# Graph attention and mixture-of-experts block: routing six tiles behind the projection, one chain of shared steps, and a new order of the last additions

## The chip, the cores and the metric

One core of one Trainium2 chip runs the kernel. The metric is the device time of one execution in microseconds (us); lower is better.

## The reference

`x` has 2048 rows of 512 values. What is computed, cut to what matters:

```python
x = x + gnn(layernorm(x), adj, ...)     # 16 heads of masked attention, then hidden @ W_out + b_out, elu
x = x + ffn(layernorm(x), ...)          # shared expert plus 2 of 16 routed experts per row

shared = silu(x @ shared_w_gate.T) * (x @ shared_w_up.T) @ shared_w_down.T   # hidden width 1408
shared = shared * sigmoid(x @ shared_gate_w.T)
probs = softmax(x @ gate_w.T); rw, sel = top_k(probs, 2); rw = rw / rw.sum(-1)
gu = einsum('nd,edf->nef', x, w_gate_up); g, h = split(gu, 2)                # width 256 each
out = einsum('nef,efd,ne->nd', silu(g) * h, w_down, combine) + shared
```

## The kernel before, in words

Matrix products are made of float16 parts: each operand is split into a high and a low part (ScalarE writes the high one, VectorE the low one), and three products of parts stand for one float32 product. The kernel has three stages on one core, and each engine has its own instruction stream; semaphores order them.

**Attention** (heads 0 to 15) ends near 478 us and is not touched by the change, but for the bias operand that is prepared in it.

**Output projection** (`output_projection`) works on 16 tiles of 128 rows. For tile t TensorE makes twelve matmuls into `p_y` (L1001) and two more that add the bias, one for its high and one for its low part (L1004). ScalarE reads `p_y` twice (L1024, L1025), makes an exponential (L1027), and, two tiles behind, the high part of the normalised rows (L1034). VectorE makes the elu (L1061), adds x (L1068), gathers moments (L1072, L1076, L1080; a power on GpSimd L1055), normalises (L1085), and two tiles behind makes the low part of the rows (L1091). SyncE then issues a transposing DMA of the rows into `x_parts` (L973) and a plain one to DRAM (L976). Both count on `rows_done`, a semaphore per row buffer; there are four buffers (`ROWS`), and ScalarE waits on it before it overwrites one (L1032 to L1034). `route(t)` on TensorE (L989, twelve small matmuls into `p_l`) makes the router's logits of tile t; it waits for `rows_done` of that tile and stands `ROUTE_LAG` = 4 tiles behind the projection in TensorE's order. The last four routes stand behind the first shared steps (`LATE_ROUTES`). Meanwhile SyncE loads the first four of eleven pieces of the shared weights (`load_shared`, 768 KB each), and ScalarE and VectorE split them after the tiles in `SPLIT_AFTER` and `LOW_SPLIT_AFTER`.

**Feed-forward** (`feed_forward`). The rows are in 8 blocks of 256 (two tiles). In each block the shared expert has 11 pieces (`FC`): step G f makes gate and up (24 matmuls, L1411 into `p_gate_up`), ScalarE makes silu (L1554), VectorE the product in two parts (`hidden_layer`, L1693, L1694, L1697), step D f adds piece f of the down product to `p_down` (6 matmuls, L1435). The order of a block is G0, G1, D0, G2, D1 ... G10, D9, D10, and only then does VectorE add both tiles of `p_down` to x (L1758, semaphore `added`); D0 of a block waits for `added` of the block before. `places` spreads these 22 steps over 30 places of a block. In block 0 VectorE also splits the remaining shared weights (`split_shared`, L1664, two pieces ahead of their use) and does the routing (`best`, `lowest`, `count_tiles`, `lay_out_slots`, `shares`); in block 1 it lays out the rows of the experts' tiles (`rows`, `mark`). Blocks 2 to 5 carry 10 expert tiles (slots) each beside the shared steps: gate-up (L1411 into `p_expert_gate_up`), down, and the loads of the experts' weights. In blocks 6 and 7 GpSimd gathers the experts' results into 12 buffers (L1401), and VectorE adds the two results of a tile to x (`add_results`, L1681) at the steps named in `SUM_TILES`; the last two tiles are added after the last shared step. SyncE saves each tile (L1338).

Of the kernel before, what the change touches and what calls it, by code (L numbers as in the profile page):

```python
# [5 lines left out]
P = 128  # L6
# [23 lines left out]
ROUTE_LAG = 4  # L30
HIGH_LAG = 2
SPLIT_AFTER = [3, 5, 7, 9]
# [20 lines left out]
LATE_ROUTES = [0, 0, 1, 1]  # L53
BEST_AT, RANKS_AT, EXPS_AT, COUNT_AT = 2, 6, 6, 8
SHARES_AT = 10
MARK_FROM = 2
# [5 lines left out]
    FEW: {(BLOCKS - 2 + (f + 4) // FC, (f + 4) % FC): [f] for f in range(14)},  # L62
# [67 lines left out]
def attention_operands(nc, ctx, sem, io, dram, keep, ident):  # L130
# [88 lines left out]
    def gpsimd(pool):  # L219
# [19 lines left out]
        pool_step.settle(pool, pool.memset(keep["pass_row"][0:1, :], 1.0))  # L239
# [302 lines left out]
def attention_heads(nc, ctx, sem, io, dram, keep, save_rest, find_empty, fill_empty):  # L542
# [91 lines left out]
    def scalar(act):  # L634
# [23 lines left out]
        def split_out():  # L658
# [3 lines left out]
            act.activation(keep["bias"][:, 0, :], keep["b_raw"][:], ACT.Copy, scale=WS).then_inc(out_high, 1)  # L662
# [31 lines left out]
    def vector(dve):  # L694
# [100 lines left out]
        for h in range(H):  # L795
# [4 lines left out]
            for j in range(T):  # L800
# [13 lines left out]
                if h == 1 and j == LOW_AT + 1:  # L814
                    split_out(0, keep["wo"][:, 1], keep["w_out_raw"][:], keep["wo"][:, 0])
                    split_out(1, keep["bias"][:, 1, :], keep["b_raw"][:], keep["bias"][:, 0, :])
                    split_out(2, keep["wr"][1][:], keep["wr_raw"][:], keep["wr"][0][:])
# [113 lines left out]
def output_projection(nc, ctx, sem, io, dram, keep):  # L931
# [25 lines left out]
    def sync(sp):  # L957
# [11 lines left out]
        load_shared(0)  # L969
        for t in range(T):  # L970
# [10 lines left out]
            if t in (1, 3, 5):  # L981
                load_shared((t + 1) // 2)
# [11 lines left out]
    def tensor(pe):  # L994
        def project(t):
# [129 lines left out]
def feed_forward(nc, ctx, sem, io, dram, keep, out, route, save_logits, roots):  # L1125
# [117 lines left out]
    def back(f):  # L1243

        return 2 if f >= 2 else (1 if f == 0 else 3)
# [27 lines left out]
    def places(i):  # L1273

        count = 3 * PER_BLOCK
# [3 lines left out]

    def row_of(t):  # L1280
        return flat(x1[:, bass.ds(t, 1), :])

    def sync(sp):
# [121 lines left out]
    def tensor(pe):  # L1405
# [9 lines left out]
        def step(i, kind, f):  # L1415
            u = i * FC + f
            q = f % 2
            if kind == "G":
                if isinstance(i, int) and i == 0:
                    pe.wait_ge(w_low_ready, f + 1)  # L1420

                wait_from(pe, act_ready, u + (1 - back(f)))
                for part in range(2):
                    mm = three(p_gu[q][:, part * BLK:(part + 1) * BLK], KC,
                               lambda a, c: w_sh[a][:, f, part, c * P:(c + 1) * P],
                               lambda b, c: x_parts[:, b, c, bass.ds(i * BLK, BLK)])
                mm.then_inc(gated, 1)
            else:
# [8 lines left out]
                mm.then_inc(downed, 1)  # L1437
# [50 lines left out]
        def body(i, used=SLOTS):  # L1488
            for k, r, now in places(i):
# [7 lines left out]
                if now:  # L1497
                    step(i, *now)
# [429 lines left out]
```

## Time and profile before

| | us |
|---|---|
| median of 3 runs | 1096.05 (1094.54 to 1098.07) |
| the profiled execution | 1094.98 |
| its span, first to last instruction | 1093.2 |
| TensorE busy | 1037.5 (95%) |
| VectorE busy | 849.8 (78%) |
| ScalarE busy | 688.7 (63%) |
| mean granted TensorE clock | 0.987 |

The profile is one execution. A busy TensorE is not necessarily TensorE at its peak, and the end of a matmul group in the timeline is modelled: its successor can start a little before it. Idle time of an engine costs something only where the chain to the end runs through it.

### The profile page before, as it was taken

Reading aid. Unit: us, or ns where it says so; the run is one execution under the profiler, and the core shown is the slowest. Engines: PE = TensorE matmul, PEld = TensorE weight load, DVE = VectorE, ACT = ScalarE, POOL = GpSimd, SP = SyncE. Lnnn points to the kernel's source line nnn. Section 1 sums busy time; section 2 is a strip of 40 time slices with the busy share of each in tenths; the row PEclk is TensorE's granted clock in tenths of the full one; section 3 lists DMA queues with packets and bytes.
Section 4 is the critical chain, followed back from the end, with each engine's and each line's share of the span. In section 5 each row is a group of like instructions: output and inputs, shape, how many; then the busy total and the mean of one; then the engine's idle time right before and its main releaser. Section 6 shows DMA issues by size and latency. Waiting matters only on the chain.

```text
span 1093.2 us, 33872 instructions
## 1 busy us (share of the span) xinstructions
PE 1037.5 (95%) x14620; PEld 868.6 (79%) x14620; DVE 849.8 (78%) x1457; ACT 688.7 (63%) x728; POOL 119.2 (11%) x179
## 2 busy tenths in 40 slices
PE   4998989999999999998889999999999999999997
PEld 4866989999999999973466777878778777876775
DVE  5759799999999999967878756677667667674664
ACT  3739799999999999945533035565555565553000
POOL 4000000000000000011100012111211211210730
PEclk9989999999999999998999999999999999999999
DMA  9960112131131113139571227777777777777851
GB/s 257 108 154 1 42 41 102 58 80 41 42 80 54 67 42 79 42 69 276 126 242 50 99 80 246 254 238 243 244 231 233 239 242 248 253 239 241 247 177 39
DMA packets 97894, 159.66 MB, mean 146 GB/s; under 512 B 38720, under 2 KB 38720, under 8 KB 95680
## 3 DMA queue, kind: packets, MB, share of 16 engines
q1 hardware_dynamic: 89520, 133.88, 38.1%
q0 software_dynamic: 8224, 23.60, 10.1%
q8 instruction: 117, 1.92, 0.7%
q14 instruction: 33, 0.27, 0.1%
HBM read 140.55 MB, written 21.10 MB: 148 GB/s over the span
## 4 chain that ended last, share of the span: by engine, by line
PE 64%; DVE 17%; ACT 10%; issue 5%; DMA 2%; SPq 1%; DVEq 0%
PE p_gate_up L1411 20%; PE p_expert_gate_up L1411 10%; PE p_down L1435 9%; ACT over L674 7%; PE acc_later L883 5%; PE p_expert_down L1411 5%; PE acc_later L886 3%; DVE own L784 3%; DVE pick L806 3%; PE p_y L1001 2%; PE p_b L265 2%; PE p_x_turned L1445 2%; DVE pick L811 2%; PE acc_first L883 2%; DMA xn_rows<-rows 1%
## 5 line engine op out<-in xcount | busy, mean ns | idle before, releaser
L674 ACT ACTIVATE over<-a_row,neg_b 128x2048 int8<-128x2048 f32 x172 | 332.4, 1998 | 0.0
L1411 PE MATMUL p_gate_up<-x_parts,w_shared_parts 128*128 128x256 f16 x2112 | 245.7, 273 | 2.6 <-issue 2.5
L883 PE MATMUL acc_later<-g,pick 128*128 128x132 f16 x2560 | 235.7, 221 | 3.3 <-DVE pick L806 3.3
L883 PEld LDWEIGHTS acc_later<-g,pick 128*128 128x128 fp8e4 x2560 | 233.3, 99 | 3.4 <-DVE pick L806 3.4
L886 PE MATMUL acc_later<-g,mask 128*128 128x66 f16 x2560 | 235.3, 197 | 0.0
L1411 PEld LDWEIGHTS p_gate_up<-x_parts,w_shared_parts 128*128 128x128 f16 x2112 | 205.1, 98 | 36.8 <-issue 3.0
L886 PEld LDWEIGHTS acc_later<-g,mask 128*128 128x128 fp8e4 x2560 | 232.9, 98 | 0.0
L883 PE MATMUL acc_first<-g,pick 128*128 128x132 f16 x1536 | 145.6, 222 | 5.9 <-DVE pick L806 4.3
L1554 ACT ACTIVATE silu<-p_gate_up 128x256 f32<-128x256 f32 x88 | 33.7, 383 | 184.6 <-PE p_gate_up L1411 184.5
L883 PEld LDWEIGHTS acc_first<-g,pick 128*128 128x128 fp8e4 x1536 | 140.2, 99 | 9.0 <-DVE pick L806 6.3
L886 PE MATMUL acc_first<-g,mask 128*128 128x66 f16 x1536 | 144.6, 197 | 0.0
L886 PEld LDWEIGHTS acc_first<-g,mask 128*128 128x128 fp8e4 x1536 | 140.3, 98 | 0.0
L1435 PE MATMUL p_down<-w_shared_parts,a_parts 128*128 128x512 f16 x528 | 128.4, 379 | 3.6 <-DVE a_parts L1697 3.6
L806 DVE TENSOR_TENSOR pick<-over,mask 128x512 int32<-128x512 int32 x172 | 116.3, 683 | 12.4 <-ACT over L674 12.2
L1411 PEld LDWEIGHTS p_expert_gate_up<-xg_t,gu 128*128 128x128 f16 x1920 | 109.9, 98 | 9.2 <-issue 3.2
L1411 PE MATMUL p_expert_gate_up<-xg_t,gu 128*128 128x128 f16 x1920 | 113.7, 219 | 1.1 <-ACT xg_t L1526 1.1
L784 DVE TENSOR_SCALAR own<-a_row,neg_b 128x2048 uint8<-128x2048 f32 x84 | 107.1, 1275 | 0.0
L1670 DVE SCALAR_TENSOR_TENSOR gu<-w_raw,gu 128x1024 f16<-128x1024 f32 x82 | 97.5, 1218 | 0.0
L1435 PEld LDWEIGHTS p_down<-w_shared_parts,a_parts 128*128 128x128 f16 x528 | 50.2, 98 | 52.8 <-DVE a_parts L1697 5.6
L1693 DVE TENSOR_TENSOR a_parts<-silu,p_gate_up 128x256 f16<-128x256 f32 x88 | 36.9, 419 | 68.1 <-ACT silu L1554 64.0
L1521 ACT ACTIVATE gu<-w_raw 128x1024 f16<-128x1024 f32 x82 | 83.0, 1048 | 0.0
L1724 DVE SCALAR_TENSOR_TENSOR dn<-w_raw,dn 128x1024 f16<-128x1024 f32 x40 | 49.0, 1225 | 41.1 <-ACT dn L1549 41.1
(201 smaller groups left out, 1284.6 us busy)
## 6 DMA issues: line engine op xcount, KB each, us to landing
w_raw<-in_w_gate_up SPq DMA_DIRECT2D x43, 1024.0 KB, 5.7
w_raw<-in_w_down SPq DMA_DIRECT2D x42, 512.0 KB, 5.8
a_row<-a_rows SPq DMA_DIRECT2D x16, 1024.0 KB, 4.9
y_rows<-y_out SPq DMA_DIRECT2D x40, 256.0 KB, 5.7
w_raw<-in_w_shared SPq DMA_DIRECT2D x11, 768.0 KB, 5.7
x<-in_x SPq DMA_DIRECT2D x8, 1024.0 KB, 8.4
mask<-in_adj_t POOLq DMA_DIRECT2D x16, 256.0 KB, 19.9
xn_rows<-rows SPq DMA_DIRECT2D x16, 256.0 KB, 2.6
```

The costliest lines, as they stand in the source:

```text
L674: act.activation(over[o % OVER][:], a_row[h % 2][:], ACT.Sign, scale=-1.0, bias=keep["neg_b"][:, h * T + j:h * T + j + 1]).then_inc(over_r ...
L784: dve.tensor_scalar(own[at % OWN][:], a_row[h % 2][:], keep["neg_b"][:, h * T + j:h * T + j + 1], float(TRUE), ALU.is_gt, ALU.mult).then_i ...
L806: dve.tensor_tensor(pick[j % RING][:].bitcast(I32), over[n % OVER][:].bitcast(I32), mask_words[:, j, :], ALU.bitwise_and).then_inc(over_us ...
L883: of_pick = pe.matmul(out, pick[j % RING][:, t * P:(t + 1) * P].bitcast(F8), operands[:, j, 0:2 * GW], start=(j == 0 and r == 0), stop=Fal ...
L886: of_mask = pe.matmul(out.rearrange("p (s c) -> p s c", s=2)[:, :, DH + 1:GW], mask[:, j, t * P:(t + 1) * P], operands[:, j, 2 * GW:3 * GW ...
L1411: mm = pe.matmul(out_ap, lhs(a, c), rhs(b, c), start=(n == 0), stop=(n == 3 * count - 1))
L1435: mm = pe.matmul(p_dn[m][:], a_parts[q][:, a, m * P:(m + 1) * P], w_sh[b][:, f, 2, :], start=(f == 0 and n == 0), stop=(f == FC - 1 and n ...
L1521: act.activation(gu16[:, 0, cs, :], gu_raw[q][:, cs, :], ACT.Copy, scale=WS).then_inc(gu_high, 1)
L1554: act.activation(silu[f % 2][:], p_gu[f % 2][:, 0:BLK], ACT.Silu, scale=1.0 / WS)\
L1670: dve.scalar_tensor_tensor(flat(gu16[:, 1, cs, :]), flat(gu_raw[q][:, cs, :]), WS, flat(gu16[:, 0, cs, :]), ALU.mult, ALU.subtract).then_i ...
L1693: dve.tensor_tensor(a_parts[q][:, 0, :], silu[q][:], up, ALU.mult).then_inc(a_high_ready, 1)
L1724: dve.scalar_tensor_tensor(flat(dn16[:, 1, :, :]), flat(dn_raw[k % 2]), WS, flat(dn16[:, 0, :, :]), ALU.mult, ALU.subtract).then_inc(dn_lo ...
```

## The change

It does six things.

1. The bias is added by one matmul in place of two: row 0 of `bias` is read for the high part and row 32 for the low one, and `pass_row` has ones in both rows.
2. `ROUTE_LAG` goes from 4 to 6: route(t) stands six tiles behind the projection. `LATE_ROUTES` has six entries, two behind each of G0, G1 and G2.
3. The four early pieces of shared weights are loaded sooner: two at the start, the others after tiles 1 and 3. ScalarE splits them after tiles 3, 5, 8 and 11.
4. The shared steps of all blocks are one chain, numbered by u = 11 i + f: G u is always followed by D u-1. So the last D of a block stands behind the first G of the next, and VectorE adds the block's `p_down` there (`add_shared`).
5. The routing work of VectorE in block 0 starts one step later; `shares` stays at step 10 and now shares it with `lay_out_slots`.
6. `add_results` for tiles 14 and 15 moves into steps 7 and 8 of the last block, ahead of the shared addition, which waits for it; the last D counts on `downed` after each of its two halves, and the saves of the result also wait for `added`.

The diff, cut to its core:

```diff
-ROUTE_LAG = 4
+ROUTE_LAG = 6
 HIGH_LAG = 2
-SPLIT_AFTER = [3, 5, 7, 9]
+SPLIT_AFTER = [3, 5, 8, 11]
...
-LATE_ROUTES = [0, 0, 1, 1]
-BEST_AT, RANKS_AT, EXPS_AT, COUNT_AT = 2, 6, 6, 8
-SHARES_AT = 10
-MARK_FROM = 2
+LATE_ROUTES = [0, 0, 1, 1, 2, 2]
+BEST_AT, RANKS_AT, EXPS_AT, COUNT_AT, SHARES_AT, ROWS_AT = 3, 7, 7, 9, 10, FC
+MARK_FROM = ROWS_AT + 2
...
-    FEW: {(BLOCKS - 2 + (f + 4) // FC, (f + 4) % FC): [f] for f in range(14)},
+    FEW: {(BLOCKS - 2 + (f + 4) // FC, (f + 4) % FC): [f] for f in range(T)},
...
-        pool_step.settle(pool, pool.memset(keep["pass_row"][0:1, :], 1.0))
+        for row in (0, DH):
+            pool_step.settle(pool, pool.memset(keep["pass_row"][row:row + 1, :], 1.0))
...
         load_shared(0)
+        load_shared(1)
...
-            if t in (1, 3, 5):
-                load_shared((t + 1) // 2)
+            if t in (1, 3):
+                load_shared((t + 3) // 2)
...
-            for b in range(2):
-                mm = pe.matmul(p_y[q][:], pass_row[:], bias[:, b, :], start=False, stop=(b == 1))
-            mm.then_inc(projected, 1)
+            pe.matmul(p_y[q][:], pass_row[:], bias[:], start=False, stop=True).then_inc(projected, 1)
...
-    steps = [("G", 0)]
-    for f in range(1, FC):
-        steps += [("G", f), ("D", f - 1)]
-    steps += [("D", FC - 1)]
+    def shared_steps(i):
+
+        for u in range(i * FC, (i + 1) * FC):
+            yield "G", u
+            if u > 0:
+                yield "D", u - 1
+        if i == BLOCKS - 1:
+            yield "D", BLOCKS * FC - 1
...
             sp.wait_ge(y_added, 2 * t + 2)
+            sp.wait_ge(added, t + 1)
...
-                mm.then_inc(downed, 1)
+                    if m == TB - 1 or u == BLOCKS * FC - 1:
+                        mm.then_inc(downed, 1)
...
+        def add_shared(i, used):
+
+            for m in range(TB):
+                t = i * TB + m
+                dve.wait_ge(downed, (i + 1) * FC + (m if i == BLOCKS - 1 else 0))
+                if i == BLOCKS - 1 and t < summed(used):
+                    dve.wait_ge(y_added, 2 * t + 2)
+                dve.scalar_tensor_tensor(x1[:, t, :], p_dn[m][:], sgate[:, t:t + 1], x1[:, t, :],
+                                         ALU.mult, ALU.add).then_inc(added, 1)
...
+                    for t in SUM_TILES[used].get((i, u % FC), ()):
+                        add_results(t, t // TB < i)
+                if now and now[0] == "D" and now[1] % FC == FC - 1:
+                    add_shared(now[1] // FC, used)
```

## Rows read from the trace of the kernel before

**Rows 1.** Busy time by stretch: PE, PEld, DVE, ACT, POOL, clock, DMA share, GB/s.

```profile
646.00:994.80 348.80, 348.72 (x3794) 276.45 (x3794) 240.59 (x378) 202.58 (x284) 59.09 (x79) 1.00 0.74 239
```

**Rows 2.** Waits in the projection, 478.75 to 545.20 us: total, times, longest of them.

```profile
DVE above L1061 <- ACT below L1027: 11.4, 9, 3.6
```

**Rows 3.** Timeline (start, duration, instruction, idle before): the path of tile 8.

```profile
516.65 0.60 ACT L1024 ACTIVATE below<-p_y 128x512 f32<-128x512 f32 x1 [1.61 <-PE p_y L1004]
...
527.80 1.23 SPq L973 DMA_TRANSPOSE x_parts<-rows  x1
...
533.36 0.31 PE L989 MATMUL p_l<-wr,x_parts 128*128 128x17 f16 x6 [1.82 <-DMA xn_rows<-rows]
```

**Rows 4.** Timeline: starts of VectorE's tiles 2, 3, 4 and 15.

```profile
489.68 0.69 DVE L1061 SCALAR_TENSOR_TENSOR above<-below,above 128x512 f32<-128x512 f32 x1 [0.20 <-ACT below L1027]
...
492.79 0.68 DVE L1061 SCALAR_TENSOR_TENSOR above<-below,above 128x512 f32<-128x512 f32 x1
...
496.43 0.69 DVE L1061 SCALAR_TENSOR_TENSOR above<-below,above 128x512 f32<-128x512 f32 x1 [0.45 <-ACT below L1027]
...
545.17 0.69 DVE L1061 SCALAR_TENSOR_TENSOR above<-below,above 128x512 f32<-128x512 f32 x1
```

**Rows 5.** Timeline: TensorE's tiles 14 and 15, route of 10 between.

```profile
536.99 2.75 PE L1001 MATMUL p_y<-wo,heads_t 128*128 128x512 f16 x12
...
540.32 2.75 PE L1001 MATMUL p_y<-wo,heads_t 128*128 128x512 f16 x12
```

**Rows 6.** Timeline of TensorE: the route of tile 13, then G1.

```profile
553.12 0.49 PE L989 MATMUL p_l<-wr,x_parts 128*128 128x17 f16 x12 [4.34 <-DMA xn_rows<-rows]
553.46 3.97 PE L1411 MATMUL p_gate_up<-x_parts,w_shared_parts 128*128 128x256 f16 x24
```

**Rows 7.** The stored rows' tile `xn_rows`: issue of its 16 DMAs to landing.

```profile
DMA to landing us min/median/max: 2.3/3.7/6.7
```

**Rows 8.** Timeline: first hidden layer, first weight split behind it, and G3.

```profile
552.60 0.42 DVE L1693 TENSOR_TENSOR a_parts<-silu,p_gate_up 128x256 f16<-128x256 f32 x1 [1.00 <-ACT silu L1554]
...
553.80 1.75 DVE L1664 SCALAR_TENSOR_TENSOR w_shared_parts<-w_raw,w_shared_parts 128x1536 f16<-128x1536 f32 x1
...
563.08 0.38 PE L1411 MATMUL p_gate_up<-x_parts,w_shared_parts 128*128 128x256 f16 x2
```

**Rows 9.** Timeline of VectorE and TensorE around the end of block 0.

```profile
594.17 0.17 DVE L1625 TENSOR_TENSOR base<-ends,tiles 128x16 f32<-128x16 f32 x1
...
598.37 0.17 DVE L1604 TENSOR_SCALAR share<-ratio 128x16 f32<-128x16 f32 x1
...
598.51 1.47 PE L1435 MATMUL p_down<-w_shared_parts,a_parts 128*128 128x512 f16 x6 [2.14 <-DVE a_parts L1697]
...
600.10 1.41 DVE L1758 SCALAR_TENSOR_TENSOR x<-p_down,sgate,x 128x512 f32<-128x512 f32 x2 [0.36 <-PE p_down L1435]
...
604.25 0.42 DVE L1638 TENSOR_TENSOR hit<-hit,key 128x256 f32<-128x256 f32 x1
...
606.28 0.42 DVE L1693 TENSOR_TENSOR a_parts<-silu,p_gate_up 128x256 f16<-128x256 f32 x1
```

**Rows 10.** Timeline of TensorE: D10, then gate-up at the edge of block 2.

```profile
643.05 1.47 PE L1435 MATMUL p_down<-w_shared_parts,a_parts 128*128 128x512 f16 x6 [0.50 <-DVE a_parts L1697]
...
646.08 0.62 PE L1411 MATMUL p_expert_gate_up<-xg_t,gu 128*128 128x128 f16 x8 [1.12 <-ACT xg_t L1526]
```

**Rows 11.** Timeline of TensorE: D10 of block 6.

```profile
1041.03 1.47 PE L1435 MATMUL p_down<-w_shared_parts,a_parts 128*128 128x512 f16 x6 [0.49 <-DVE a_parts L1697]
```

**Rows 12.** Timeline of the end.

```profile
1084.76 1.47 PE L1435 MATMUL p_down<-w_shared_parts,a_parts 128*128 128x512 f16 x6 [0.49 <-DVE a_parts L1697]
1086.27 1.41 DVE L1758 SCALAR_TENSOR_TENSOR x<-p_down,sgate,x 128x512 f32<-128x512 f32 x2 [1.57 <-PE p_down L1435]
1087.78 2.99 DVE L1681 SCALAR_TENSOR_TENSOR x<-w_raw,share,x 128x512 f32<-128x512 f32 x4
```

**Rows 13.** Timeline of VectorE at the edge of blocks 2 and 3.

```profile
733.88 1.40 DVE L1758 SCALAR_TENSOR_TENSOR x<-p_down,sgate,x 128x512 f32<-128x512 f32 x2
```

More of the change, by code:

```diff
@@ L1273, in places @@
     def places(i):
-        count = 3 * PER_BLOCK
+        count, steps = 3 * PER_BLOCK, list(shared_steps(i))
         for g in range(count):
@@ L1413, in three, with step @@
             return mm
-        def step(i, kind, f):
-            u = i * FC + f
-            q = f % 2
+        def step(kind, u):
+            i, f = divmod(u, FC)
+            q = u % 2
             if kind == "G":
-                if isinstance(i, int) and i == 0:
+                if i == 0:
                     pe.wait_ge(w_low_ready, f + 1)
-                wait_from(pe, act_ready, u + (1 - back(f)))
+                wait_from(pe, act_ready, u - 1)
                 for part in range(2):
@@ L1497, in body @@
                 if now:
-                    step(i, *now)
-                    if isinstance(i, int) and i == 0 and now[0] == "G" and now[1] in LATE_ROUTES:
-                        for n, f in enumerate(LATE_ROUTES):
-                            if f == now[1]:
-                                route(pe, T - ROUTE_LAG + n)
-                    if isinstance(i, int) and now == ("D", RANKS_AT) and i == 0:
-                        ranks()
-                    if isinstance(i, int) and now[0] == "D" and i == 1 and MARK_FROM <= now[1] < MARK_TO:
-                        use_marks(now[1])
+                    step(*now)
+                if now and now[0] == "G" and now[1] in LATE_ROUTES:
+                    for n, f in enumerate(LATE_ROUTES):
+                        if f == now[1]:
+                            route(pe, T - ROUTE_LAG + n)
+                if now and now[0] == "D" and now[1] == RANKS_AT:
+                    ranks()
+                if now and now[0] == "D" and MARK_FROM <= now[1] < MARK_TO:
+                    use_marks(now[1])
             if isinstance(i, int) and i == FIRST_BLOCK - 1:
@@ L1528, in body @@
         def body(i, used=SLOTS):
-            zero = isinstance(i, int) and i == 0
             for k, r, now in places(i):
@@ L1550, in body @@
                 if now and now[0] == "G":
[L1551 to L1554 removed]
+                    u = now[1]
+                    act.wait_ge(gated, u + 1)
+                    act.activation(silu[u % 2][:], p_gu[u % 2][:, 0:BLK], ACT.Silu, scale=1.0 / WS)\
                        .then_inc(silu_ready, 1)
[L1556 to L1558 removed]
+                    if 4 <= u + 2 < FC:
+                        split_shared(u + 2)
+                    if u == EXPS_AT:
                         act.wait_ge(exps_in, 1)
@@ L1671, in split_gu, with summed, add_results @@
                                      flat(gu16[:, 0, cs, :]), ALU.mult, ALU.subtract).then_inc(gu_low, 1)
-        def add_results(t):
+        def summed(used):
+            return 1 + max(t for now in SUM_TILES[used].values() for t in now)
+        def add_results(t, behind_shared):
             dve.wait_ge(y_in[t % (Y_BUFS // 2)], 32 * (2 * t // Y_BUFS + 1))
@@ L1712, in body @@
         def body(i, used=SLOTS):
-            zero = isinstance(i, int) and i == 0
-            one = isinstance(i, int) and i == 1
-            final = isinstance(i, int) and i == BLOCKS - 1
+            final = i == BLOCKS - 1
             for k, r, now in places(i):
@@ L1754, in body @@
                     split_gu(0, 0, h)
-            dve.wait_ge(downed, i * FC + FC)
-            for m in range(TB):
-                dve.scalar_tensor_tensor(row_of(i * TB + m), p_dn[m][:], sgate[:, bass.ds(i * TB + m, 1)],
-                                         row_of(i * TB + m), ALU.mult, ALU.add).then_inc(added, 1)
             if final:
-                for t in range(1 + max(t for now in SUM_TILES[used].values() for t in now), T):
-                    add_results(t)
+                for t in range(summed(used), T):
+                    add_results(t, True)
         all_blocks(dve, body)
```

67 lines of the change are left out of this document (27 added, 40 removed).

## The prediction

> **What bounds the kernel now.** I read the busy table by stretch first. From 646.00 to 994.80 us TensorE is busy 348.72 of 348.80 us at full clock [rows 1]: nothing there can be gained but by less work, and the change takes no work out of it. That leaves the projection, the shared steps of blocks 0, 1, 6 and 7, and the end.
>
> The waits of the projection come next. VectorE waits 11.4 us for ScalarE there [rows 2], and ScalarE in turn waits for TensorE. So the slow one is TensorE, though it has too little work to be the limit: the timeline shows why. Tile 8 leaves the projection at 516.65 us, its rows are issued to the transposing DMA at 527.80, and its route runs at 533.36 [rows 3]. That is 16.7 us, and route(8) stands between project(12) and project(13). So project(13) can't start before 17.0 us (route included) have passed since the end of project(8): five tiles in 17.0 + 3.1 = 20.1 us, 4.0 us a tile. VectorE's tiles 4 to 15 measure 48.74 us for 11 [rows 4], 4.4 a tile, weight splits and stretches of low clock included. **The loop through DMA and route is the pacemaker**, not an engine.
>
> **Part 1, the lag of six.** The same path now has seven tiles to pass in: 20.1 / 7 = 2.9 us. What is late next? VectorE, when it never waits, starts tiles 3.11 us apart (489.68 to 492.79) [rows 4]. TensorE takes 3.33 us for project and route (536.99 to 540.32) [rows 5]; part 2 takes one 512-column matmul of 2.75 / 12 = 0.23 us from it: 3.10. Both are just above 2.9, so the bound is 3.1 us a tile. VectorE's two weight splits inside cost 1.75 us each (an operation of the same shape) [rows 8]. Eleven tiles then take 11 x 3.11 + 2 x 1.75 = 37.7 in place of 48.74: 11.0 us. ScalarE gets its third and fourth split close to a full tile's work, for which I take off 0.4: **10.6 us** earlier at VectorE's tile 15.
>
> The two routes more that stand behind the shared steps are six small matmul groups in all where there were four, 0.34 us each [rows 6]; they moved, and add nothing. The loads that are issued earlier by SyncE have 0.6 us of issue each, in gaps of its queue; the transposes wait for nothing of it but the DMA engines (rival A). The second memset of `pass_row` is at the very start, ahead of GpSimd's wait for x, and used only 470 us later. The last weights' split is no longer waited for.
>
> **Part 2, the start of the shared steps.** Shift everything by 10.6: VectorE's first hidden layer is at 542.0, its end and the start of the split of piece 2 at 543.2, the end of that at 544.95 [rows 8]. Route 13 is at 542.5 [rows 6]. G0 and G1 have run before, in the time in which TensorE waited. But TensorE will have been idle again ahead of route 13 about as long as now, 4.34 us, and now this left G1 with half of its matmuls at 1.2 GHz, 3.97 us [rows 6]. So D0 (six matmuls, 1.3 us at full clock) starts at 543.2 and takes 2.6: 545.8. A pair of G and D is (1084.76 - 1041.03 - 0.49) / 11 = 3.93 us [rows 11, 12], so G alone 2.6. G2 ends at 548.4, the two routes at 549.1, D1 at 550.4, and there G3 starts; it starts at 563.08 now [rows 8]. **12.7 us** gained up to here, 10.6 of it from part 1.
>
> **Part 3, the edge of blocks 0 and 1.** D10 of block 0 waits 2.14 us for VectorE now [rows 9]. In the chain it stands one G later and waits for nothing. But VectorE has more in this place: step 10 carries `lay_out_slots` (598.37 - 594.17 less a hidden layer of 1.2 [rows 8] = 3.0 us) and `shares` (up to 599.7, 1.4 us), then hidden layer 11 (1.2), `rows` (606.28 - 604.25 = 2.0) and only then the addition (1.4) for which D11 waits [rows 9]. Count from the start of G11: G10 ends 1.3 before it and hidden layer 10 follows 0.6 later (the wait of 0.49 behind a D of 1.3 and a hidden layer of 1.2 leave 0.6 between the end of G and the hidden layer [rows 11]), so the addition ends 0.5 + 3.0 + 1.4 + 1.2 + 2.0 + 1.4 = 9.5 us after it. D11 could start after G11, D10, G12, 2.6 + 1.3 + 2.6 = 6.5. A stall of 3.0 takes the place of 2.14, and VectorE's later start with the routing takes some 0.4 of small waits away: **-0.5 us**.
>
> **Part 4, the other edges.** Blocks 1 to 2: gate-up of the first slot starts 4.8 us after G10's end (646.08 against 643.05 - 0.50 - 1.3) [rows 10], D10 done. Without D10 it still waits for VectorE: 0.6, 1.2 for the hidden layer, two halves of a weight split of 1.15 each (an estimate: 1024 of 1536 elements of 1.75 us [rows 8]) = 4.1; it gains 0.7 and pays the D of 1.3 later: **-0.5**. Blocks 2 to 6: the stretch is full [rows 1]; 0. Blocks 6 to 7: the wait of 0.49 at D10 goes [rows 11]; but the addition now stands behind `add_results` of tile 7: 0.6, hidden layer 1.2, two additions of 0.75 [rows 12], shared addition 1.4 = 4.7 us after G's end, where D could start after 3.9. 0.5 - 0.8 = **-0.3**. Queued behind the waiting D is all of TensorE, so these stalls count in full.
>
> **Part 5, the end.** Now the last D starts at 1084.76, two shared additions end at 1087.7, and four additions of results end at 1090.77 [rows 12]. Then, the addition for tile 14 runs while TensorE makes the second half, and that for tile 15 ends 0.75 after 1086.3, at 1087.05: **3.7 us**. The four moved additions (3.0 us) go into two steps of 3.93 us, of which VectorE uses 1.2 + 1.5 then: hidden; if that cover failed it would be 1.5 each.
>
> **Sum.** 12.7 - 0.5 - 0.5 - 0.3 + 3.7 = 15.1 us. The profiled execution took 1094.98 us, so 1079.9; it stood 1.07 under the median of the runs, so I say **1081.0 us**.
>
> **Rivals.**
> A. *The row buffers become the pacemaker.* ScalarE overwrites a row buffer only after the DMAs of four tiles before: 4 x 3.11 = 12.4 us, of which high part and low part take up to a tile's 3. So it decides from 9.4 us between issue and landing. Rows 3 show 5.6 us with both DMAs (527.80 to 533.36); the plain one alone is 3.7 in the median, 6.7 at most [rows 7], that is about 8 with the 1.3 of the transpose's issue. The four early loads and two of x are crowded into fewer tiles now. If two rounds of the four buffers land after 11 us, each is 1.6 late: +3 us, 1084; at worst four tiles more at 4.4 for 3.1 and a late start, +7, 1088. Chance 0.15. The Trainium skill's page "DMA: Bandwidth & Descriptors", section "Queues, rings and completion order", has each DMA engine consume the descriptors of a queue in ring order; SyncE's transposes would thus stand behind the loads issued before them. By that rule this rival's 1084 would be the result. The spread of 3.7 to 6.7 us agrees with it.
> B. *The low clock stays.* A stretch of it costs 1.3 us at G1 (3.97 for 2.6) [rows 6]. If D0 and its small work don't end it, G2 is slow too, and if one more falls into the projection, where the loop leaves TensorE no slack: +2.6, 1083.6. Against it: TensorE's gaps shrink to those behind VectorE's weight splits, 1.75 us at most. Chance 0.12. "TensorE: Matmul & The Clock Gate", section "What's actually happening", in the Trainium skill holds that the low clock is the default and that activity releases it; it speaks for G2 being slow as well.
> C. *The loop was not what paced it*, and the change does not do what the lag says: then TensorE gains the bias matmul, 11 x 0.23 = 2.5, and the end 3.7, less 1.3 at the edges: 1096.05 - 4.9 = 1091. Against it: 4.0 worked out and 4.4 measured. Chance 0.04; half of its spread is within 0.3%.
> D. *Slower.* In blocks 2 to 5 the addition stands inside the slots, and if it slid behind the next slot's hidden layer (1.2) and weight split (2.3) as well, D of the new block would wait 3.0 + 3.5 = 6.5 us at each of four edges: 26 us, 1107. It decides from an addition that ends later than G, the slot's gate-up and its down product, 2.6 + 2.6 + 1.3 = 6.5 us, after the last D. Now it starts at 733.88 and takes 1.40 [rows 13], some 3 us after that D: 3 us of slack, chance 0.02.
> E. *More.* No low clock at D0 (1.3) and a smaller stall at D11 (1.2): 1078.5. Chance 0.07.
> The forecast has 0.60.
>
> **How the numbers follow.** The range takes in A's worst and all of E: 1077.5 to 1088. About 0.3% (3.3 us) is what a measurement of this kernel can tell from no change. Faster by more: A, B, E, the forecast and half of C, 0.96; within: 0.02; slower: 0.02.
>
> **What will show it.** Starts of VectorE's tiles 3.1 us apart, tile 15 near 534.6 us; TensorE's waits for the rows' DMA in the projection near zero; G3 near 550.4 with D0 slow; a stall near 3 us at D11 with VectorE's addition as its releaser, 0.8 at the first D of block 7, none in blocks 2 to 5; 346 to 349 us of full TensorE there; last addition of results before the last D, and some 2.5 us from the last addition to the end. Tiles 3.5 us apart and ScalarE waiting for rows' DMA ahead of L1034 would show rival A. The prediction is wrong above all if the stage does not reach 3.1 us a tile.

## The result, and the profile after

The changed kernel takes 1082.88 us in the median (1079.98 to 1084.36, 4 runs); the kernel before, timed beside it, 1096.07 us (1094.54 to 1098.07, 4 runs). The ratio is 0.9875, with a 95% interval of 0.9848 to 0.9903: 1.25% faster. Forecast were 1081.0 us and a range of 1077.5 to 1088.

The profiled execution took 1083.76 us with a span of 1082.0, 0.9 above its median; the one of before stood 1.1 under its own. So the two spans differ by 11.2 us where the medians differ by 13.2.

Busy table of the changed kernel by stretch, with the columns of [rows 1]: the full stretch, D11 with G13, and the edge of blocks 1 and 2.

```profile
646.00:988.00 342.00, 341.15 (x3701) 269.85 (x3698) 238.31 (x373) 198.63 (x277) 55.34 (x76) 1.00 0.75 241
...
594.76:600.34 5.58, 5.58 (x31) 3.74 (x31) 2.64 (x11) 0.00 (x0) 0.00 (x0) 0.69 0.92 340
...
633.76:641.53 7.77, 5.36 (x66) 5.21 (x64) 2.77 (x4) 2.34 (x4) 2.14 (x2) 0.78 0.38 96
```

The long stretch is as full as in [rows 1]: its 0.85 us of idle time are the start of the wait at the entry to block 6, at 988.22 below. The other two are not at full speed: their granted clock is 0.69 and 0.78, so part of each ran at 1.2 GHz.

Waits of the changed kernel from 478 to 560 us (total, times, longest), the answer to [rows 2]:

```profile
ACT rows L1033 <- DVE normal L1084: 15.4, 14, 2.5
...
PE p_l L990 <- DMA xn_rows<-rows: 6.3, 6, 2.1
...
DVE above L1060 <- ACT below L1026: 1.9, 3, 1.0
```

VectorE's 11.4 us of waiting have become 1.9, and ScalarE now waits for VectorE: the pacemaker has moved to VectorE. TensorE's granted clock rose with it, from 0.95 (478.70 to 545.20 us before) to 1.00 (478.70 to 535.00 after): before, the twelve matmuls of two tiles took 4.12 and 4.22 us for 2.75, after, those of none. So up to 2.8 us of what tiles 4 to 15 gained can be the clock and not the lag itself; that share was not measured by itself.

Timeline of the changed kernel (start, duration, instruction, idle before and its releaser), projection and start of the shared steps, the answer to [rows 3 to 6, 8]:

```profile
496.57 0.69 DVE L1060 SCALAR_TENSOR_TENSOR above<-below,above 128x512 f32<-128x512 f32 x1 [0.46 <-ACT below L1026]
...
511.63 0.46 PE L990 MATMUL p_l<-wr,x_parts 128*128 128x17 f16 x12 [2.13 <-DMA xn_rows<-rows]
...
534.60 0.68 DVE L1060 SCALAR_TENSOR_TENSOR above<-below,above 128x512 f32<-128x512 f32 x1
...
541.18 0.48 PE L990 MATMUL p_l<-wr,x_parts 128*128 128x17 f16 x12 [1.28 <-DMA xn_rows<-rows]
543.37 2.74 PE L1432 MATMUL p_down<-w_shared_parts,a_parts 128*128 128x512 f16 x6 [1.70 <-DVE a_parts L1707]
545.90 3.87 PE L1408 MATMUL p_gate_up<-x_parts,w_shared_parts 128*128 128x256 f16 x24
...
550.21 1.45 PE L1432 MATMUL p_down<-w_shared_parts,a_parts 128*128 128x512 f16 x6
551.50 2.78 PE L1408 MATMUL p_gate_up<-x_parts,w_shared_parts 128*128 128x256 f16 x24
```

VectorE's tile 4 starts at 496.57, tile 15 at 534.60: 38.03 us for eleven tiles, where it was 48.74 [rows 4]. D0 is at half clock (2.74 for 1.46) as forecast, but G2 is slow too (3.87 for 2.78). Before them TensorE waited 1.56, 1.28 and 1.70 us, with a route or two between, where the kernel before had the one wait of 4.34 [rows 6]. G3 is at 551.50, 11.6 us earlier than in [rows 8].

Timeline of the same execution at the edges and the end, the answer to [rows 9 to 12]: end of block 0, edge of block 2, the first G of block 6, D77 (the D behind the first G of block 7), and the end.

```profile
584.63 2.78 PE L1408 MATMUL p_gate_up<-x_parts,w_shared_parts 128*128 128x256 f16 x24
...
585.56 0.17 DVE L1622 TENSOR_TENSOR base<-ends,tiles 128x16 f32<-128x16 f32 x1
...
588.57 0.16 DVE L1601 TENSOR_SCALAR share<-ratio 128x16 f32<-128x16 f32 x1
...
591.17 0.42 DVE L1635 TENSOR_TENSOR hit<-hit,key 128x256 f32<-128x256 f32 x1
...
593.20 1.41 DVE L1692 SCALAR_TENSOR_TENSOR x<-p_down,sgate,x 128x512 f32<-128x512 f32 x2
...
594.76 1.64 PE L1432 MATMUL p_down<-w_shared_parts,a_parts 128*128 128x512 f16 x6 [3.43 <-DVE x L1692]
596.18 4.32 PE L1408 MATMUL p_gate_up<-x_parts,w_shared_parts 128*128 128x256 f16 x24
600.34 1.46 PE L1432 MATMUL p_down<-w_shared_parts,a_parts 128*128 128x512 f16 x6
...
636.78 4.47 PE L1408 MATMUL p_expert_gate_up<-xg_t,gu 128*128 128x128 f16 x48 [2.41 <-DVE gu L1667]
641.08 0.61 PE L1443 MATMUL p_x_turned<-ident,xg 128*128 128x128 f16 x8
641.53 2.78 PE L1408 MATMUL p_gate_up<-x_parts,w_shared_parts 128*128 128x256 f16 x24
...
988.22 2.03 PE L1408 MATMUL p_gate_up<-x_parts,w_shared_parts 128*128 128x256 f16 x17 [1.06 <-issue]
...
1040.03 1.46 PE L1432 MATMUL p_down<-w_shared_parts,a_parts 128*128 128x512 f16 x6 [0.74 <-DVE x L1692]
...
1077.21 1.47 PE L1432 MATMUL p_down<-w_shared_parts,a_parts 128*128 128x512 f16 x6 [0.49 <-DVE a_parts L1707]
1078.07 1.41 DVE L1692 SCALAR_TENSOR_TENSOR x<-p_down,sgate,x 128x512 f32<-128x512 f32 x2 [0.92 <-PE p_down L1432]
```

VectorE's queue at the end of block 0 is what the forecast laid out: `lay_out_slots` at 585.56, `shares` at 588.57, `rows` at 591.17, and only at 593.20 the addition for which D11 waits. At the edge of block 2 the gate-up of the first slot waits 2.41 for VectorE's split. Behind both waits the next work runs slowly: from D11 to D12 5.58 us where a D and a G take 1.29 + 2.62 = 3.91, and the gate-up 4.30 (636.78 to 641.08) for 2.68. That is 1.67 and 1.62 us.

The same points in both traces of spans, and the forecast for each. "Gained" is the time of before less that of after; the rows of before that have no group are its D12 at 608.97, the G behind the first gate-up of block 2 at 649.22, and the first G of block 6 at 997.30 behind 2.46 us of idle time.

| up to | before | after | gained | forecast |
|---|---|---|---|---|
| G3 | 563.08 | 551.50 | 11.6 | 12.7 |
| D12, past edge 0/1 | 608.97 | 600.34 | 8.6 | 12.2 |
| past edge 1/2 | 649.22 | 641.53 + 1.3 for D21 | 6.4 | 11.7 |
| last D | 1084.76 | 1077.21 | 7.6 | 11.4 |
| end of the span | 1093.2 | 1082.0 | 11.2 | 15.1 |

Between the edge 1/2 and the last D it comes out 1.2 better: the wait at the entry to block 6 is 1.06 for 2.46 (+1.4), the edge 6/7 costs 0.2.

### The profile page after: what moved, and what is told of

Its sections match the earlier page's. It is cut to its first block, busy times and chain, and to the rows that moved or that the text cites. A ratio compares the mean times of both kernels' runs of the same rounds, so it can differ in the third digit from the quotient of the medians.

```text
span 1082.0 us, 33857 instructions
## 1 busy us (share of the span) xinstructions
PE 1036.5 (96%) x14604; PEld 871.3 (81%) x14604; DVE 849.6 (79%) x1457; ACT 688.4 (64%) x728; POOL 119.3 (11%) x180
## 4 chain that ended last, share of the span: by engine, by line
PE 64%; DVE 20%; ACT 9%; issue 5%; DMA 1%; DVEq 0%; SPq 0%; POOL 0%; POOLq 0%
PE p_gate_up L1408 19%; PE p_expert_gate_up L1408 10%; PE p_down L1432 9%; PE acc_later L883 6%; ACT over L674 6%; PE p_expert_down L1408 5%; PE acc_later L886 4%; DVE own L784 3%; PE acc_first L883 3%; DVE pick L806 2%; PE p_b L265 2%; PE p_x_turned L1443 2%; DVE pick L811 1%; PE acc_first L886 1%; PE p_a L265 1%
```

## The experiments

Three groups of kernels ran, each group on one chip beside the kernel before, which had medians of 1096.25, 1093.47 and 1095.88 us in them. So the medians of different groups can stand up to some 2.8 us apart for no reason of the kernel; the ratios have each group's own before under them, but their intervals are 0.3 to 0.6% wide (3 to 6 us), so smaller differences are read from places in the traces, each compared within one execution. Where a start of tile 15 is compared, it is counted from the start of the first tile of the same trace, since the end of attention varies by half a microsecond.

The theory: the loop through DMA and route paced the projection, its removal is nearly all of the gain, and the chain of steps pays part of it back at two edges. The rivals: the early loads, the single bias matmul or the new order do it.

### The lag: four, five and seven tiles

Changed kernel with the old lag:

```diff
-ROUTE_LAG = 6
+ROUTE_LAG = 4
...
-LATE_ROUTES = [0, 0, 1, 1, 2, 2]
+LATE_ROUTES = [0, 0, 1, 1]
```

> The changed kernel with ROUTE_LAG back at 4 and four late routes; everything else stays changed. Theory (the loop through the rows' DMA and the route paces the projection): 16.7 us from the end of project(t) to route(t), 0.3 for the route, and a project that is now 2.8 make five tiles in 19.8, 4.0 us a tile; VectorE's tile 15 starts near 543 us (534.6 with lag 6), and the kernel takes 1082.9 + 8 to 9 = 1091.5 us. Rival (the earlier loads or the single bias matmul freed the stage, the lag only moved small matmuls): tile 15 stays within 2 us of 534.6, and the time near 1084.

Measured: 1095.72 us (1091.68 to 1098.35, 10 runs), ratio 0.9995 (0.9976 to 1.0014).

With a lag of five (`LATE_ROUTES = [0, 0, 1, 1, 2]`):

> The changed kernel with the routing five tiles behind, not six (the last five routes stand behind the shared steps). Theory (the loop project, DMA, route paces the stage): about 19.8 us over six tiles, 3.3 us a tile, just above VectorE's 3.1; VectorE's tile 15 near 537, that is 2.0 to 2.5 us later than with six, and 1084.5 to 1085 us in all. Rival (four was one too few and any longer lag is as good, since VectorE is next at once): tile 15 near 534.6 to 535 and 1083 us. Rival (the early loads or the bias are what helps): 1083 too, with the waits for the rows' DMA unchanged. With four tiles it was 543.2 and 1095.7.

Measured: 1084.19 us (1081.81 to 1087.49), ratio 0.9919 (0.9898 to 0.994).

With seven (`LATE_ROUTES = [0, 0, 1, 1, 2, 2, 2]`):

> The changed kernel with the routing seven tiles behind, the last seven routes behind the shared steps. Theory (with six, VectorE's own work of 3.11 us a tile and two weight splits is what paces the projection): nothing changes, tile 15 within 0.3 us of 534.6 (counted from the same first tile) and 1082 to 1084 us; only TensorE's waits for the rows' DMA get shorter. Rival (the loop through DMA and route still costs with six, as the waits of 6.3 us for these DMAs might say): tile 15 near 534.1 or earlier and 1081 to 1082.

Measured: 1083.29 us (1081.91 to 1085.06), ratio 0.9882 (0.9853 to 0.991).

VectorE's last tile in the timeline of lag four:

```profile
543.19 0.69 DVE L1060 SCALAR_TENSOR_TENSOR above<-below,above 128x512 f32<-128x512 f32 x1 [0.17 <-ACT below L1026]
```

The same of lag five:

```profile
536.75 0.68 DVE L1060 SCALAR_TENSOR_TENSOR above<-below,above 128x512 f32<-128x512 f32 x1
```

And of lag seven:

```profile
535.18 0.68 DVE L1060 SCALAR_TENSOR_TENSOR above<-below,above 128x512 f32<-128x512 f32 x1
```

Counted from the first tile (484.52 before; 485.19, 484.90, 485.04 and 485.62 with four to seven) it is 60.65 us before, 58.00 with four, 51.85 with five, 49.56 with six and 49.56 with seven. The step from six to seven is 0.00, from five to six 2.3 (forecast 2.0 to 2.5). The loop still costs with five, and from six on VectorE is the pacemaker. Of the 6.3 us that TensorE still waits for the rows' DMA with six, 2.8 are in the projection and 3.6 behind G0 and G1; with seven it is 4.2 us in all, and the last tile is where it was. So these waits do not set VectorE's pace.

The totals say less than the tiles. Those of five and six can't be told apart: 1.3 us between the medians, 0.0044 between ratios whose intervals overlap. At G3, counted from the first tile, five is only 0.6 us later than six (67.07 against 66.46), for its D0 and G2 ran at full clock, behind a slow G1 of 5.28.

The total of lag4 missed its 1091.5 by 4 us. Against the changed kernel the medians differ by 12.8 us and the two profiled spans by 10.6 (1092.6 less 1082.0). Of these the last tile has 8.4, G3 9.4 (75.82 against 66.46 from the first tile, with a G1 of 5.19 behind a wait of 3.09) and D11 a further 1.1, for it ran at half clock there. The other 2 us between the medians have no place in these two executions.

Against the kernel before, the ratio is 1 within 0.2%: the other parts together gain nothing without the lag. Lag4 has the 3.7 at the end and starts its last tile 2.0 earlier than before, but D11 waits 3.43 and the gate-up at edge 1/2 waits 2.41, each with slow work behind it.

### The bias as two matmuls again

The diff cut to the matmuls; the operand `bias` and the ones of `pass_row` go back with them:

```diff
-            pe.matmul(p_y[q][:], pass_row[:], bias[:], start=False, stop=True).then_inc(projected, 1)
+            for b in range(2):
+                mm = pe.matmul(p_y[q][:], pass_row[:], bias[:, b, :], start=False, stop=(b == 1))
+            mm.then_inc(projected, 1)
```

> The changed kernel with two bias matmuls again. Theory (VectorE at 3.11 us a tile and TensorE at 3.10 are level as limits of the projection): TensorE goes to 3.32 us a tile and paces it; tiles 6 to 15 lose 0.2 each, less what VectorE's two weight splits (1.75 us each) hide, since TensorE catches up there: tile 15 starts 0 to 2 us later than 534.6, the kernel takes 1083 to 1085 us. Rival (the bias matmul is a main part of the gain): 16 x 0.22 = 3.5 us, 1086.4 or more.

Measured: 1082.98 us (1081.71 to 1084.20), ratio 0.9892 (0.9864 to 0.992). First to last tile takes 49.95 us, 0.4 more. Two projections stand 3.32 us apart on TensorE there and 3.11 in the changed kernel, but VectorE's two weight splits of 1.75 us let TensorE catch up. So the second bias matmul costs next to nothing: 0.4 us in the trace, which the medians (1082.98 and 1082.88) can't resolve. Its timeline has something else to show, the same two edges with the same waits:

```profile
595.78 1.46 PE L1434 MATMUL p_down<-w_shared_parts,a_parts 128*128 128x512 f16 x6 [3.43 <-DVE x L1694]
597.07 2.78 PE L1410 MATMUL p_gate_up<-x_parts,w_shared_parts 128*128 128x256 f16 x24
...
636.13 2.84 PE L1410 MATMUL p_expert_gate_up<-xg_t,gu 128*128 128x128 f16 x48 [2.41 <-DVE gu L1669]
```

The waits are of the same length to 0.01 us, and nothing behind them is slow. The low clock is thus not a fixed price of these waits.

### The loads as before

```diff
-        load_shared(1)
...
-            if t in (1, 3):
-                load_shared((t + 3) // 2)
+            if t in (1, 3, 5):
+                load_shared((t + 1) // 2)
```

> The changed kernel with the loads of the four shared weight quarters issued as before, the second, third and fourth at tiles 1, 3 and 5 and not at the start, at 1 and at 3. Theory (loads are hidden, and only ScalarE's third and fourth split, now at tiles 8 and 11, need them): no change, 1082 to 1084, tile 15 within 0.5 us of 534.6, and the transposes' issue on SyncE of 3.0 us at tiles 3 to 5 spread otherwise. Rival (early loads are needed, since each takes over 10 us under the crowd of row transfers): a wait of ScalarE or VectorE for the weights of 1 to 3 us and 1085 to 1086. Rival (crowding of the early tiles costs): 1081.

Measured: 1086.58 us (1084.65 to 1088.93), ratio 0.9938 (0.9921 to 0.9956). The first rival comes nearest: a wait for the weights, though a longer one than its 1 to 3 us, and a median 0.6 above its range. Timeline of ScalarE and VectorE in the projection: the second split, and VectorE's tile behind it.

```profile
504.31 1.48 ACT L1036 ACTIVATE w_shared_parts<-w_raw 128x1536 f16<-128x1536 f32 x1 [3.85 <-DMA w_raw<-in_w_shared]
...
507.31 0.69 DVE L1059 SCALAR_TENSOR_TENSOR above<-below,above 128x512 f32<-128x512 f32 x1 [4.42 <-ACT below L1025]
...
538.58 0.68 DVE L1059 SCALAR_TENSOR_TENSOR above<-below,above 128x512 f32<-128x512 f32 x1
```

ScalarE waits 3.85 for the second piece, VectorE 4.42 for ScalarE, and the last tile is 4.0 later (53.51 against 49.56). In the kernel before, ScalarE waited for weights too, 0.42 and 2.04 us, under cover of the slower loop. The earlier loads are a condition of the lag's full gain. How large the loss is in the total is less sharp: 3.7 us between medians of different groups, 0.0063 between the ratios (some 7 us), and 4.3 at G3 in the traces.

### The lag alone, on the kernel before

```diff
-ROUTE_LAG = 4
+ROUTE_LAG = 6
...
-LATE_ROUTES = [0, 0, 1, 1]
+LATE_ROUTES = [0, 0, 1, 1, 2, 2]
```

> The kernel before with the lag of six and nothing else: the loads at tiles 1, 3 and 5, the splits behind tiles 3, 5, 7 and 9, the old steps and the old end. Theory (the lag takes away the loop, but the loads become the pacemaker): ScalarE waits for weights at the second split as in late_loads (3.9 us), and for the third and fourth, now one and two tiles earlier, again by 2 to 3.5 us each: tile 15 at 540 to 543 in place of 534.6, and 1091 to 1094 us. Rival (a wait at one split moves all that follows, so the later ones find their data): tile 15 near 538.5 as in late_loads, and 1087 to 1089.

Measured: 1088.28 us (1087.20 to 1091.80), ratio 0.9919 (0.9892 to 0.9946). The two theories share this one. Timeline of ScalarE's second and third split and VectorE's last tile:

```profile
504.58 1.48 ACT L1038 ACTIVATE w_shared_parts<-w_raw 128x1536 f16<-128x1536 f32 x1 [3.48 <-DMA w_raw<-in_w_shared]
...
513.56 1.48 ACT L1038 ACTIVATE w_shared_parts<-w_raw 128x1536 f16<-128x1536 f32 x1 [2.12 <-DMA w_raw<-in_w_shared]
...
540.51 0.69 DVE L1061 SCALAR_TENSOR_TENSOR above<-below,above 128x512 f32<-128x512 f32 x1
```

Two waits for weights, as the theory has it, and none at the fourth split; tile 15 is where the theory put it. The total is the rival's: the lag alone is worth 7.6 (1095.88 less 1088.28), though its last tile comes only 5.5 us sooner than before on the same count (60.65 less 55.18). The other 2 us lie behind that tile: at G3 it is 7.4 us (78.56 before and 71.16 here, from the first tile), with a G1 at full clock (2.78 for 3.97) behind shorter waits. Its profiled execution is the slowest of its four, with slow work behind D10's wait of 2.15 and behind the 2.36 at the entry to block 6 (4.41 for 2.79).

### The end as before

```diff
-    FEW: {(BLOCKS - 2 + (f + 4) // FC, (f + 4) % FC): [f] for f in range(T)},
+    FEW: {(BLOCKS - 2 + (f + 4) // FC, (f + 4) % FC): [f] for f in range(14)},
...
-                    if m == TB - 1 or u == BLOCKS * FC - 1:
-                        mm.then_inc(downed, 1)
+                mm.then_inc(downed, 1)
...
-                dve.wait_ge(downed, (i + 1) * FC + (m if i == BLOCKS - 1 else 0))
+                dve.wait_ge(downed, (i + 1) * FC)
```

> The changed kernel with the end as before: the last D tells VectorE only when it is whole, the results of tiles 14 and 15 are added behind the last two shared additions. Theory: from the start of the last D to the end of the last addition 6.0 us in place of 2.3, nothing else moves: 1082.9 + 3.7 = 1086.6 us. Rival (the end is set by the output's DMAs, of which the last is issued per tile and would be half hidden): +2 us, 1085.

Measured: 1086.10 us (1085.37 to 1087.67), ratio 0.99 (0.9873 to 0.9926). Timeline of its end:

```profile
1077.66 1.47 PE L1432 MATMUL p_down<-w_shared_parts,a_parts 128*128 128x512 f16 x6 [0.49 <-DVE a_parts L1706]
1079.16 1.41 DVE L1691 SCALAR_TENSOR_TENSOR x<-p_down,sgate,x 128x512 f32<-128x512 f32 x2 [1.56 <-PE p_down L1432]
1080.49 2.98 DVE L1681 SCALAR_TENSOR_TENSOR x<-w_raw,share,x 128x512 f32<-128x512 f32 x4
```

From the last D's start to the last addition's end 5.8 us, and 2.3 in the changed kernel (1077.21 to 1078.07 + 1.41): 3.5, and 3.2 between the medians. The new order of the last additions is worth its forecast.

### The chain undone

The last D of each block stands at the block's end again, the rest as in the changed kernel:

```diff
-            if u > 0:
+            if u > i * FC:
                 yield "D", u - 1
-        if i == BLOCKS - 1:
-            yield "D", BLOCKS * FC - 1
+        yield "D", (i + 1) * FC - 1
```

> The changed kernel with the last D of each block back behind D9 of the same block, ahead of the next G; all else stays changed. Theory (the chain of steps gained nothing at the edges, since the additions of a block now stand behind VectorE's work of the next): at the edge of blocks 0 and 1 D10 waits 0.5 and D11 about 0.5 in place of the 3.6 seen, and G13 isn't slowed by the low clock (1.7); at the edge to block 2 0.5 + 1.1 us of waits replace 2.4 and a slow gate-up (1.8); at 6 to 7 0.5 replaces 0.75. Together some 6 us less: 1077 us. Rival (the chain removes waits, as it is meant to): the waits of before come back, 2.1 + 0.5 + 0.5: 1086 us.

Measured: 1082.89 us (1081.59 to 1083.88), ratio 0.9884 (0.9856 to 0.9911). Neither. Timeline of TensorE: D10, D11, and the edge of block 2.

```profile
587.28 1.47 PE L1431 MATMUL p_down<-w_shared_parts,a_parts 128*128 128x512 f16 x6 [0.90 <-DVE a_parts L1706]
588.58 5.40 PE L1407 MATMUL p_gate_up<-x_parts,w_shared_parts 128*128 128x256 f16 x48
594.21 1.47 PE L1431 MATMUL p_down<-w_shared_parts,a_parts 128*128 128x512 f16 x6 [0.22 <-DVE a_parts L1706]
...
637.54 4.32 PE L1407 MATMUL p_expert_gate_up<-xg_t,gu 128*128 128x128 f16 x48 [3.41 <-DVE gu L1666]
```

The stall at D11 shrinks from 3.43 to 0.90 + 0.22, but the gate-up at edge 1/2 waits 3.41, more than the 2.41 of the changed kernel and the 1.1 expected, and is slow as well (4.32); two small waits of 0.5 for VectorE's parts come back, and the wait at the entry to block 6 is 1.87. In this execution the last tile was also 1.1 later (50.66 against 49.56, ScalarE having kept VectorE waiting 1.00 at tile 10), so its places can't be added up to 0.1 us. The chain by itself, in this form, is worth nothing measurable.

### Edge 0/1 eased

```diff
-BEST_AT, RANKS_AT, EXPS_AT, COUNT_AT, SHARES_AT, ROWS_AT = 3, 7, 7, 9, 10, FC
+BEST_AT, RANKS_AT, EXPS_AT, COUNT_AT, SHARES_AT, ROWS_AT = 3, 7, 7, 9, 8, FC + 1
```

> The changed kernel with two constants moved: shares at step 8 in place of 10, and the rows and marks one step later (12 to 18 in place of 11 to 17), so that VectorE does 3.4 us less between hidden layer 10 and the addition for which D11 waits. Theory (that addition is what D11 waits for, and TensorE's gap there is what drops its clock for G13): the stall of 3.6 us shrinks to 0 to 0.3, G13 takes 2.6 in place of 4.3, and the kernel takes 1082.9 - 5 = 1078 us. Rival (the low clock comes from the thin work before, or the stall moves to the later steps with the marks): the stall goes but G13 or G14 is still slow or waits: 1079.5 to 1082.

Measured: 1076.93 us (1076.71 to 1077.94), ratio 0.9836 (0.9808 to 0.9863). The intervals of this ratio and of the changed kernel's (0.9848 to 0.9903) overlap at their ends, but their runs don't (1077.94 at most against 1079.98 at least). The gain is 5.95 us between the medians and 0.0039 between the ratios, some 4 us. TensorE's timeline at the edge:

```profile
590.97 1.46 PE L1432 MATMUL p_down<-w_shared_parts,a_parts 128*128 128x512 f16 x6
592.26 2.78 PE L1408 MATMUL p_gate_up<-x_parts,w_shared_parts 128*128 128x256 f16 x24
```

D11 waits for nothing and G13 is at full clock. With the slow work behind it the stall had cost 3.43 + 1.67 = 5.1 us; in this execution the gate-up at edge 1/2 was at full clock as well.

### Edge 1/2 eased

The first slot's transposes, its split and the copy of its rows stand two G earlier, behind G20; shown for VectorE, alike on TensorE and ScalarE:

```diff
+                    if u == FIRST_BLOCK * FC - 2:
+                        for h in range(2):
+                            split_gu(0, 0, h)
...
-            if isinstance(i, int) and i == FIRST_BLOCK - 1:
-                for h in range(2):
-                    split_gu(0, 0, h)
```

> The changed kernel with the first slot's transposes, its gate-up split and row copy placed behind the second last G of block 1 and not at the block's end. Theory: VectorE has the split done before TensorE comes to the gate-up, so the wait of 2.41 us there goes, and with it the low clock behind it (1.8 us in the profiled execution): 1.082.9 less 2.4 to 4.2, about 1079. Rival (the stall is only moved: the expert weights or gathered rows of the first slot have not landed so early, or VectorE's split now delays the hidden layer of G22 or G23): 1082 to 1083, with a wait of 2 us at the transposes or at D21.

Measured: 1078.99 us (1078.42 to 1081.84), ratio 0.987 (0.9851 to 0.989). The median is the expected one, but the ratio is that of the changed kernel (0.9875) to 0.0005, as before was low in this group. The timeline decides it:

```profile
599.40 0.81 PE L1432 MATMUL p_down<-w_shared_parts,a_parts 128*128 128x512 f16 x3
...
633.27 2.84 PE L1408 MATMUL p_expert_gate_up<-xg_t,gu 128*128 128x128 f16 x48
...
636.39 2.78 PE L1408 MATMUL p_gate_up<-x_parts,w_shared_parts 128*128 128x256 f16 x24
```

From D12 to the G behind the first gate-up it is 36.99 us, and 41.19 in the changed kernel (600.34 to 641.53): 4.2 us, of which 2.41 are the wait and 1.62 the low clock. D11 still waits 3.42 here.

### All three edges

Both edits, and in blocks 6 and 7 the results' additions behind the shared one:

```diff
-                    for t in SUM_TILES[used].get((i, u % FC), ()):
-                        add_results(t, t // TB < i)
                 if now and now[0] == "D" and now[1] % FC == FC - 1:
                     add_shared(now[1] // FC, used)
+                if now and now[0] == "D":
+                    for t in SUM_TILES[used].get((i, (now[1] + 1) % FC) if now[1] + 1 < BLOCKS * FC else None, ()):
+                        add_results(t, t // TB < i)
```

> The changed kernel with three edges eased: shares two steps earlier and the row numbers one step later (as in edge01), the first slot's split two G earlier (as in edge12), and in blocks 6 and 7 the addition of a tile's results behind the shared addition, not ahead of it. Theory: the three effects add, 5.9 measured for the first, 2.4 to 4.2 minus what the first already gave at this edge (its gate-up was at full clock) for the second, 0.7 for the third: 1082.9 - 5.9 - 2.4 - 0.7 = 1073.9 us, with no wait over 1 us of TensorE between G3 and the last D but for the branch. Rival (the first had its 5.9 largely from a happier clock, which all would share): 1076.

Measured: 1074.49 us (1073.88 to 1075.04), ratio 0.9819 (0.9803 to 0.9835), below the interval of the changed kernel; 0.6 us from the expected 1073.9. All waits of TensorE between 544 and 1000 us, total, times, longest:

```profile
PE p_down L1432 <- DVE a_parts L1707: 1.7, 1, 1.7
PE p_gate_up L1408 <- issue: 1.2, 1, 1.2
```

What is left is D0, which waits for VectorE at the start, and the entry to block 6. This version beats both kernels. That it beats edge01 too is not shown by the times, as the intervals overlap (0.9803 to 0.9835 and 0.9808 to 0.9863); that the waits at all three edges are gone is.

## Why the prediction was right or wrong

**What bounds the kernel: right.** The loop was the pacemaker: up to the last tile, going back to four costs 8.4 us and to five 2.3, and seven changes nothing. In the total, lag four takes back all of the gain, some 13 us, but not all of that is the loop's: about 2 us of the 10.6 in the traces lie behind the last tile, in waits and slow matmuls. And the lag needs the earlier loads: by itself it is worth 7.6.

**Part 1, the lag: right in its size.** Tiles 4 to 15 were worked out at 37.7 + 0.4 = 38.1 us and took 38.03; tile 15 was forecast near 534.6 and starts at 534.60. The tenth is luck: the 0.4 was taken off for ScalarE's third and fourth split, and these cost nothing; VectorE waited 0.46 at tile 6 (503.32), behind the second. The statement that the four loads add nothing was right only because of where the change puts them: left in their old places they cost 4 us. The prediction had given this edit no price. TensorE's waits for the rows' DMA in the projection are not near zero, but 2.8 us; they fall into time that TensorE has to spare. Rival A did not come about: ScalarE never waited for a row buffer.

**Part 2, the start: wrong by 1.1 of 12.7 us.** "G2 at full clock" failed: from its start to the next work it took 3.71 (545.90 to 549.61) for 2.62, as rival B said. In other executions the group itself took 2.93 (edge12) or 3.00 (lag7), but 3.96 to 4.50 for 2.78 in edge01, all_edges, old_order, old_tail, late_loads and two_bias. In lag4 and lag5 it was G1 that was slow (5.19 and 5.28), and G2 ran at full clock. The Trainium skill's page "TensorE: Matmul & The Clock Gate", section "What's actually happening", has activity release the low clock and calls the moment run-variable; both agree with these rows.

**Part 3, edge 0/1: the step that failed most.** Forecast was a loss of 0.5, measured one of 3.0. The stall was 3.43 in place of 3.0 (0.4 of it since the hidden layer of step 10 starts 1.0 behind G10's end, not 0.6; the durations of VectorE's five pieces of work held to 0.1). The larger part is the low clock behind the stall, 1.67 us, which no term of the sum had, though [rows 6] show the same at G1 after an idle time of 4.34. And 0.4 of small waits that were to go had not been in the path.

**Part 4, the other edges.** Edge 1/2: forecast −0.5 (its own terms, 0.7 less 1.3, give −0.6), measured −2.2. The gate-up starts 4.3 us after the end of the last G where 4.1 was worked out, and the rest is the low clock again, 1.62. Edge 6/7: −0.3 forecast, −0.2 measured, with a stall of 0.74 for 0.8. Blocks 2 to 5: none, as forecast; rival D is out. At the entry to block 6 1.4 us came for free, from no step of the prediction.

**Part 5, the end: right**, 3.7 forecast, 3.6 in the table (11.2 less 7.6), 3.2 to 3.5 in the experiment.

**The sum.** The missed terms are −1.1, −2.5, −1.7 and +1.4: 11.2 for 15.1 us on the profiled basis. The median came out nearer, 1.9 above the forecast, as the profiled execution of after has both slow stretches and lies above its median. Less 1.67 and 1.62 its 1083.76 would be 1080.5; the fastest run has 1079.98, and a mean clock of 0.990 where the profiled one has 0.984. The four runs fit this in order, 1079.98 and 1082.01 us at 0.990 and 0.989, 1083.76 and 1084.36 at 0.984, but for runs without a trace it was not shown where the clock was low. So the mechanism of the gain was right, while the closeness of the total is in part luck: the stretches of low clock that the sum had no term for were partly offset by a gain at block 6 that nobody had forecast, and the two profiled executions lie on opposite sides of their medians.

## What to carry to other kernels

Where the engines of a stage wait for each other in a ring and none is full, look for a path through DMA and back that a later item stands behind, divide its length by the number of items in flight, and raise that number until an engine's own work is longer; then look at once at the loads that the slower pace had covered. When steps are strung into one chain, list what the helping engine has queued ahead of the operation that the chain now waits for: two constants moved by two steps and one step were worth 4 to 6 us here. And price a stall of TensorE at its length plus, perhaps, a stretch at half clock behind it.

## What the hardware did that was not expected

**Behind equal waits the clock was low in some executions and not in others.** Behind the wait of 3.42 or 3.43 us at D11, D11 or the G behind it was slow in the changed kernel, lag4, lag7, edge12 and old_tail (the G 3.20 to 4.41 us), and at full clock (2.78) in two_bias, lag5 and late_loads. Behind the wait of 2.41 at the gate-up it was slow in the changed kernel, lag4 and old_tail, and not in two_bias, edge01, lag5, late_loads and lag7. Each of these executions is of another version of the kernel, and what decides was not tested.

**A transposing DMA can take three times as long to issue.** SyncE's queue in the changed kernel's timeline:

```profile
502.44 3.01 SPq L974 DMA_TRANSPOSE x_parts<-rows  x1
...
506.11 0.47 SPq L965 DMA_DIRECT2D w_raw<-in_w_shared  x1
506.62 3.60 SPq L974 DMA_TRANSPOSE x_parts<-rows  x1
...
514.61 1.27 SPq L974 DMA_TRANSPOSE x_parts<-rows  x1
```

Three in a row take 3.01, 3.60 and 3.05 us, between loads of x and of the weights that were issued at 497.64, 501.53 and 506.11; it is 1.23 in [rows 3] and 1.27 afterwards. But one right behind a load of x (495.68) also took 1.23, and what makes it long was not tested. Route 3, whose rows the first of the three turns, has the longest wait for rows, 2.13 us, with six tiles of slack. The plain DMA of the rows takes about as long from issue to landing as before, 3.6 us in the median and 7.5 at most, for 3.7 and 6.7 [rows 7].

**The entry to block 6 is shorter with the chain.** TensorE's idle time there was 2.46 before, 2.36 in lag6_alone and 1.87 in old_order, which all have the last D at the block's end, and 0.88 to 1.32 in the changed kernel and all its other versions. The cause was not tried.
